# Expert layer: bias folded into the weights through a constant added to each normalised value, and the choice of experts made for two batches at once

### Which function is being tuned?

```python
def _L0_ffn_ref(x, router_w, router_b, expert_w, expert_b):
    B, N, D, C, E, K = (8, 8192, 128, 128, 8, 2)
    router_probs = jax.nn.softmax(x @ router_w + router_b, axis=-1)
    top_p, top_i = jax.lax.top_k(router_probs, K)
    top_p = top_p / jnp.sum(top_p, axis=-1, keepdims=True)
    expert_out = jnp.einsum('bnd,edc->bnec', x, expert_w) + expert_b
    gathered = jnp.take_along_axis(expert_out, top_i[..., None], axis=2)
    return jnp.einsum('bnk,bnkc->bnc', top_p, gathered)
...
x = x + _L0_conv_ref(_ln_c(x), ...)      # windowed attention, 4x192x128x128
t = _to_tokens(x)                        # 98304 tokens of 128 values
t = t + _L0_ffn_ref(_ln_t(t), L0_ffn_router_w, L0_ffn_router_b, L0_ffn_expert_w, L0_ffn_expert_b)
```

### Which lines change?

The normalised value of each token gets 1.0 added in all its 128 elements, within the shift that ScalarE applies anyway. For each expert output and each router output a constant is added to its column of weights: (bias minus the sum of the column) / 128. Since a normalised token sums to zero, the product of the shifted token and the shifted weights is the old product plus the bias. The two bias matmuls of each tile and their rows are gone, and the router's bias is no longer added on VectorE. The sums of the columns are made once, with matmuls against ones.

The choice is made for two batches at once: 14 steps on 128x128 tiles for every two batches in place of 16 steps on 128x64 tiles for each batch, two of them in a slot, beside weighings 0 and 2. All preparing jobs get leads that are ten slots longer. In the diff the removed lines of the steps of the choice are left out; they stand in the listing above.

```diff
@@ -138,7 +138,7 @@
     done(pool.tensor_scalar(diff, diff, 0.25, eps, ALU.mult, ALU.add))
 
 
-def rstd(pool, done, settle, tmp, scale_out, shift_out, minus_half):
+def rstd(pool, done, settle, tmp, scale_out, shift_out, minus_half, more=0.0):
 
     total, diff, spread = tmp
     settle()
@@ -146,7 +146,7 @@
     settle()
     done(pool.tensor_tensor(spread, total, scale_out, ALU.mult))
     settle(True)
-    return pool.tensor_scalar(shift_out, spread, -0.5, 0.0, ALU.mult, ALU.add)
+    return pool.tensor_scalar(shift_out, spread, -0.5, more, ALU.mult, ALU.add)
 
 
 def attention(nc, x, wq, wk, wv, gamma, beta, x2, turns=TURNS):
@@ -959,17 +959,21 @@
 
 
 
-AUX_JOBS = (("turn0", 10), ("turn1", 10), ("logits", 7))
+
+CONSTANT = 1.0
+
+
+
+AUX_JOBS = (("turn0", 20), ("turn1", 20), ("logits", 17))
 LEAD = dict(AUX_JOBS)
-CHOOSE_LEAD, CHOOSE_STEPS = 7, 16
-GAP_LEAD = 5
-STATS_LEADS = ((25, (0, 1, 2, 3)), (24, (4, 5, 6, 7)))
-SCALES_LEAD = 21
-NORM_LEADS = ((15, (0, 1, 2)), (14, (3, 4, 5)), (13, (6, 7)))
-BIAS_ROWS = (0, 32, 64)
-FIRST = -25
+CHOOSE_LEAD, CHOOSE_STEPS, STEPS_A_SLOT = 8, 14, 2
+TWO = 2 * TILES
+GAP_LEAD = 4
+STATS_LEADS = ((35, (0, 1, 2, 3)), (34, (4, 5, 6, 7)))
+SCALES_LEAD = 31
+NORM_LEADS = ((25, (0, 1, 2)), (24, (3, 4, 5)), (23, (6, 7)))
+FIRST = -35
 LOADS_AHEAD = 5
-GATE_STEPS = 16
 MOE_STEPS_A_TURN = RING * (TILES + RSTD_STEPS)
 
 
@@ -1024,82 +1028,85 @@
         r_raw = sb("r_raw", [D, E])
         r_parts = sb("r_parts", [D, 2 * E], F32R)
         r_bias = sb("r_bias", [TILE, E])
-        b_raw = sb("b_raw", [128, E * D])
-        b_rest = sb("b_rest", [128, E * D])
-        b_part = sb("b_part", [128, E * D], F32R)
-        b_rows = sb("b_rows", [128, E * D], F32R)
-        b_one = sb("b_one", [128, TILE], F32R)
+        b_raw = sb("b_raw", [D, E * D])
+        ones = sb("ones2", [D, D])
+        e_sum = sb("e_sum", [D, E * D])
+        r_sum = sb("r_sum", [D, E])
         ident = sb("ident2", [128, 128])
-        number = sb("number", [TILE, TILES, E])
+        number = sb("number", [TILE, TWO, E])
         minus_half = sb("minus_half2", [TILE, TILES])
         counts = sb("counts", [TILE, 2, TILES, 6])
         stat_tmp = sb("stat_tmp", [TILE, 3, TILES])
         t_scale = sb("t_scale", [TILE, 2, 2, TILES])
-        logits = sb("logits", [TILE, TILES, E])
-        top = sb("top", [TILE, TOP, TILES])
-        top_no = sb("top_no", [TILE, TOP, TILES])
-        equal = sb("equal", [TILE, TILES, E])
-        gap = sb("gap", [TILE, 4, TILES])
-        gate2 = sb("gate2", [TILE, TILES])
-        chosen = sb("chosen", [TILE, TOP, TILES, E])
-        gate = sb("gate", [TILE, RING // 2, TILES, E])
+        logits = sb("logits", [TILE, TWO, E])
+        top = sb("top", [TILE, TOP, TWO])
+        top_no = sb("top_no", [TILE, TOP, TWO])
+        equal = sb("equal", [TILE, TWO, E])
+        gap = sb("gap", [TILE, 4, TWO])
+        chosen = sb("chosen", [TILE, TOP, TWO, E])
+        gate = sb("gate", [TILE, RING // 2, TWO, E])
 
         ps_y = [[ctx.enter_context(nc.psum_tensor(f"ps_y{i}{j}", [TILE, 512], F32)) for j in range(2)]
                 for i in range(YBANKS)]
         ps_a = [ctx.enter_context(nc.psum_tensor(f"ps_a{i}", [128, 512], F32)) for i in range(AUX)]
 
 
-        set_in, set_const, set_step = sem("set_in"), sem("set_const"), sem("set_step")
+        set_in, set_const, set_step, summed_up = sem("set_in"), sem("set_const"), sem("set_step"), sem("summed_up")
         with nc.Block() as block:
             @block.sync
             def _(sp):
-                sp.wait_ge(set_const, 7)
-                n = 0
                 with nc.allow_non_contiguous_dma(reason="router weights, once"):
                     sp.dma_start(e_raw, expert_w.rearrange("e d c -> d e c")).then_inc(set_in, 16)
                     sp.dma_start(r_raw[:], router_w).then_inc(set_in, 16)
                     sp.dma_start(r_bias[:], router_b.unsqueeze(0).broadcast_to([TILE, E])).then_inc(set_in, 16)
-                    n += 3
-                    for r in BIAS_ROWS:
-                        sp.dma_start(b_raw[r:r + 1, :], expert_b.rearrange("(a e) d -> a (e d)", a=1)
-                                     ).then_inc(set_in, 16)
-                        n += 1
-                sp.wait_ge(set_in, 16 * n)
+                    sp.dma_start(b_raw[:], expert_b.rearrange("(a e) d -> a (e d)", a=1).broadcast_to([D, E * D])
+                                 ).then_inc(set_in, 16)
+                sp.wait_ge(set_in, 16 * 4)
 
             @block.gpsimd
             def _(pool):
                 pool.memset(ident[:], 0.0).then_inc(set_const, 1)
                 pool.memset(minus_half[:], -0.5).then_inc(set_const, 1)
-                pool.memset(b_raw[:], 0.0).then_inc(set_const, 1)
-                pool.memset(b_rows[:].bitcast(F32), 0.0).then_inc(set_const, 1)
-                pool.memset(b_one[:].bitcast(F32), 0.0).then_inc(set_const, 1)
-                pool.wait_ge(set_const, 5)
+                pool.memset(ones[:], 1.0).then_inc(set_const, 1)
+                pool.wait_ge(set_const, 3)
                 pool.affine_select(out=ident[:], in_=ident[:], compare_op=ALU.not_equal, fill=1.0, base=0,
                                    pattern=[[-1, 128]], channel_multiplier=1).then_inc(set_const, 1)
                 for e in range(E):
                     last = pool.memset(number[:, :, e:e + 1], float(e - E))
                 last.then_inc(set_const, 1)
 
+            @block.tensor
+            def _(pe):
+                pe.wait_ge(set_const, 3)
+                pe.wait_ge(set_in, 16 * 4)
+                flat = e_raw.rearrange("p e w -> p (e w)")
+                for b in range(2):
+                    pe.matmul(ps_y[0][b][:], ones[:], flat[:, b * 512:(b + 1) * 512], start=True, stop=True)
+                pe.matmul(ps_a[0][:, 0:E], ones[:], r_raw[:], start=True, stop=True).then_inc(summed_up, 1)
+
             @block.vector
             def _(dve):
-                dve.wait_ge(set_in, 16 * (3 + len(BIAS_ROWS)))
-                dve.wait_ge(set_const, 7)
-                for r in BIAS_ROWS:
-                    dve.memset(b_one[r:r + 1, :].bitcast(F32), 1.0)
-                hi, mid, lo = (slice(r, r + 1) for r in BIAS_ROWS)
+                dve.wait_ge(set_in, 16 * 4)
+                dve.wait_ge(set_const, 5)
+                dve.wait_ge(summed_up, 1)
+                for b in range(2):
+                    cols = slice(b * 512, (b + 1) * 512)
+                    dve.scalar_tensor_tensor(out=e_sum[:, cols], in0=ps_y[0][b][:], scalar=-CONSTANT, in1=b_raw[:, cols],
+                                             op0=ALU.mult, op1=ALU.add)
+                dve.scalar_tensor_tensor(out=r_sum[:], in0=ps_a[0][:, 0:E], scalar=-CONSTANT, in1=r_bias[:],
+                                         op0=ALU.mult, op1=ALU.add).then_inc(set_step, 1)
+                dve.wait_ge(set_step, 1)
+                e_flat = e_raw.rearrange("p e w -> p (e w)")
+                dve.scalar_tensor_tensor(out=e_flat, in0=e_sum[:], scalar=1.0 / (D * CONSTANT), in1=e_flat,
+                                         op0=ALU.mult, op1=ALU.add)
+                dve.scalar_tensor_tensor(out=r_raw[:], in0=r_sum[:], scalar=1.0 / (D * CONSTANT), in1=r_raw[:],
+                                         op0=ALU.mult, op1=ALU.add).then_inc(set_step, 1)
+                dve.wait_ge(set_step, 2)
                 dve.tensor_copy(e_hi[:], e_raw)
-                dve.tensor_copy(r_parts[:, 0:E], r_raw[:])
-                dve.tensor_copy(b_rows[hi, :], b_raw[hi, :])
-                dve.tensor_copy(b_part[:], b_raw[:]).then_inc(set_step, 1)
-                dve.wait_ge(set_step, 1)
+                dve.tensor_copy(r_parts[:, 0:E], r_raw[:]).then_inc(set_step, 1)
+                dve.wait_ge(set_step, 3)
                 dve.tensor_tensor(e_lo[:], e_raw, e_hi[:].bitcast(F32), ALU.subtract)
                 dve.tensor_tensor(r_parts[:, E:2 * E], r_raw[:], r_parts[:, 0:E].bitcast(F32), ALU.subtract)
-                dve.tensor_tensor(b_rest[:], b_raw[:], b_part[:].bitcast(F32), ALU.subtract).then_inc(set_step, 1)
-                dve.wait_ge(set_step, 2)
-                dve.tensor_copy(b_rows[mid, :], b_rest[mid, :])
-                dve.tensor_copy(b_part[:], b_rest[:]).then_inc(set_step, 1)
-                dve.wait_ge(set_step, 3)
-                dve.tensor_tensor(b_rows[lo, :], b_rest[lo, :], b_part[lo, :].bitcast(F32), ALU.subtract)
 
 
         t_landed = [sem(f"t_landed{i}") for i in range(RING)]
@@ -1117,6 +1124,7 @@
         summed = [sem(f"summed{i}") for i in range(PAIRS)]
         moe_step = sem("moe_step")
         gate_step = sem("gate_step")
+        logits_half = sem("logits_half")
         sum_step = sem("sum_step")
         out_stored = [sem(f"out_stored{i}") for i in range(2)]
 
@@ -1201,14 +1209,12 @@
                     wait(pe, dve_read[y], before)
                     wait(pe, act_read[y], before)
```

(160 more changed lines are left out.)

### What did one profiled run look like?

One profiled execution on the slowest core, in us unless ns is written; L12 is line 12 of the kernel. 1 busy time (PEld: TensorE's weight loads), 2 busy tenths in 40 slices (PEclk: granted clock), 3 DMA queues, 4 the chain that ended last, 5 costly groups with the idle time before them and its releaser, 6 DMA issues. The chain is left out here.

```text
span 5523.3 us, 143004 instructions
## 1 busy us (share of the span) xinstructions
PE 5132.6 (93%) x39981; PEld 3952.9 (72%) x39981; DVE 4030.5 (73%) x9968; ACT 3781.1 (68%) x8436; POOL 3396.4 (61%) x6621
## 2 busy tenths in 40 slices
PE   4999999999999999999998999996999999999999
PEld 3766676666666666676676766764888888888887
DVE  4666666666666666666666666665999999999998
ACT  3767666666676676676676766764777777777777
POOL 5555554555555555555555555555888888888888
PEclk9999999999999999999999999997999999999999
DMA  3665665665666665665665666663111111111111
GB/s 78 154 160 149 154 159 148 155 156 151 156 153 153 156 156 149 157 156 150 154 156 148 152 158 152 155 155 109 59 62 60 62 62 59 59 62 60 62 62 58
DMA packets 363706, 678.70 MB, mean 123 GB/s; under 512 B 91103, under 2 KB 130267, under 8 KB 362910
## 3 DMA queue, kind: packets, MB, share of 16 engines
q1 hardware_dynamic: 355110, 667.85, 45.9%
q10 hardware_dynamic: 7800, 2.01, 0.2%
HBM read 172.05 MB, written 108.53 MB: 51 GB/s over the span
## 5 line engine op out<-in xcount | busy, mean ns | idle before, releaser
L684 DVE TENSOR_REDUCE neg_max<-ps_s 128x4 f32<-128x1024 f32 x975 | 1190.5, 1221 | 638.3 <-PE ps_s L384 635.5
L529 ACT ACTIVATE prob<-ps_t 128x1024 f32<-128x1024 f32 x972 | 994.8, 1023 | 645.1 <-PE ps_t L400 636.3
L1267 ACT ACTIVATE scaled<-ps_y,gate 128x128 f32<-128x128 f32 x3072 | 875.0, 375 | 431.1 <-PE ps_y L1209 418.8
L421 PE MATMUL ps_o<-prob,v_sb 128*32 128x256 f32 x7776 | 1030.7, 386 | 15.7 <-ACT prob L529 15.7
L384 PE MATMUL ps_s<-st 96*128 96x256 f32 x3900 | 684.3, 299 | 175.2 <-DMA st<-nat 105.3
L1401 DVE SCALAR_TENSOR_TENSOR part<-ps_y,gate,part 128x128 f32<-128x128 f32 x2304 | 790.5, 343 | 31.9
L384 PEld LDWEIGHTS ps_s<-st 96*128 96x128 f32 x3900 | 554.4, 198 | 266.7 <-DMA st<-nat 127.8
L400 PE MATMUL ps_t<-st 97*128 97x256 f32 x3888 | 671.3, 296 | 21.3 <-DMA st<-max_rows 21.1
L421 PE MATMUL ps_r<-prob,ones 128*32 128x256 f32 x5184 | 688.1, 386 | 0.0
L400 PEld LDWEIGHTS ps_t<-st 97*128 97x128 f32 x3888 | 562.4, 194 | 142.7 <-ACT prob L529 74.1
L421 PEld LDWEIGHTS ps_o<-prob,v_sb 128*32 128x32 f32 x7776 | 367.8, 109 | 386.9 <-issue 95.6
(11 more groups left out here) (178 smaller groups left out, 12210.2 us busy)
## 6 DMA issues: line engine op xcount, KB each, us to landing
st<-nat SPq DMA_DIRECT2D x3936, 96.0 KB, 2.2
t_in<-mixed SPq DMA_DIRECT2D x101, 512.0 KB, 3.6
out_dram<-t_out SPq DMA_DIRECT2D x192, 256.0 KB, 2.1
y<-in_x_dram SPq DMA_DIRECT2D x152, 256.0 KB, 2.7
acc<-in_x_dram SPq DMA_DIRECT2D x148, 256.0 KB, 3.0
mixed<-acc SPq DMA_DIRECT2D x111, 256.0 KB, 2.3
mixed<-acc SPq DMA_DIRECT2D x185, 128.0 KB, 2.4
y<-in_x_dram SPq DMA_DIRECT2D x304, 64.0 KB, 2.6
```

The source lines that it names most:

```text
L421: mm = pe.matmul(bank[first:first + HD, cols], left, prob[:, h, half * SEQ:(half + 1) * SEQ], start=(half == 0), stop=(half == 1), tile_po ...
L529: act.activation(prob[:, 2 * pair:2 * pair + 2, :].rearrange("p h s -> p (h s)"), ps_t[:], ACT.Exp, scale=SCALE).then_inc(exp_done, 1)
L684: dve.tensor_reduce(neg_max[:, k % 2, 4 * pair:4 * pair + 4], ps_s[:].rearrange("p (a t) -> p a t", a=4), AX.X, ALU.max, negate=True).then ...
L1267: last = act.activation(scaled[:, p, slot % 2, e - ON_DVE, :], ps_y[y][1][:, (e - ON_DVE) * D:(e - ON_DVE + 1) * D], ACT.Copy, scale=gate[ ...
```

### How long did it take before?

| What | Value |
|---|---|
| time before, median of 3 | 5504.74 us (5494.27 to 5504.76) |
| profiled execution, its own time | 5525.05 us |
| its span | 5523.3 us |
| TensorE busy | 5132.6 us, 93% |
| VectorE busy | 4030.5 us, 73% |
| ScalarE busy | 3781.1 us, 68% |
| GpSimd busy | 3396.4 us, 61% |
| mean granted TensorE clock | 0.976 |

### What did the forecast say?

TensorE bounds the expert stage before, VectorE after: 15.9 us less about 0.4 plus 0.5 to 1 is 16.5 a batch, 86 us less over 96 batches, about 5 given back. Forecast 5425 us, between 5355 and 5500.

### What happened to the run time?

The kernel now needs 1.6% less time.

| Kernel | Median, us | Range, us |
|---|---|---|
| before | 5504.75 | 5494.27 to 5509.26 |
| after | 5416.09 | 5412.04 to 5425.08 |

The ratio is 0.9844 (95% interval 0.9824 to 0.9864), 89 us less. The forecast was 5425 us, between 5355 and 5500.

What follows compares the result with a forecast made beforehand.

Steps and rivals of the forecast that it cites:

- TensorE set the pace before: Expert stage: TensorE, never idle for long, sets the pace at 17.39 us for a batch of eight tiles.
- TensorE's gain would not be seen whole: Expert stage: 3.7 us a batch come off TensorE, but VectorE becomes the limit at 16.5 us, 0.9 us less.
- Less waiting of the choice for GpSimd: Choice on VectorE: half as many costly operations, so waits for GpSimd fall from about 1.4 us a batch to 1.0.
- The sum: Expert-stage batch: VectorE's 15.9 us, less about 0.4 of waits and choice, plus 0.5 to 1 of latency and loop ends: 16.5.
- The loop ends: VectorE's idle time in the expert stage, 1.5 us a batch, can be used except some 0.5 at loop ends.
- Run-up and preparation: The longer run-up and the new weight preparation give back about 5 us.
- The way to the other side: Expert stage: GpSimd holds up wider choice operations and delays loads; 17.5 us a batch, about 5520 us; slower had chance 0.08.

Runs made afterwards that it cites:

- The fold alone: The kernel before with the bias folded into the weights and no bias matmuls, keeping its own choice for each batch and its leads: 5426.92 us, ratio 0.9831.

### Why was the prediction right, and where a step of it missed?

The main cause: the bias matmuls were on the path, since TensorE set the pace of the expert stage, and only about a quarter of their time could be won, as VectorE was almost as slow. The fold alone, with the old choice and the old leads, took 0.9831 (0.9811 to 0.9852) of the time before; the whole change took 0.9844 (0.9824 to 0.9864). The choice for two batches with its longer leads added nothing measurable.

**TensorE set the pace before.** The prediction said that a batch took 17.4 us by TensorE's own work. Right: TensorE was busy 396 of 400 us. With two matmuls of zeros put back where the bias matmuls had been, the changed kernel took 1.0051 (1.0032 to 1.0070) of the time before: all of the gain was lost.

**TensorE's gain would not be seen whole.** It said that 3.7 us a batch come off TensorE but that VectorE becomes the limit at 16.5 us. Right in place, and close in size: six batches (one pass of the loop) went from 105.8 to 99.8 us, 16.6 us each. The start was 17.6 and not 17.4 us, as the 17.4 left out the ends of the loop while the 16.5 had them in, so 1.0 us a batch was won and not 0.9. Two runs show that VectorE's order sets the pace now. With two more matmuls taken from every tile the ratio was 0.9824 (0.9808 to 0.9840), no clear change, and TensorE's waits for VectorE grew from 83.0 to 188.5 us in 1,000. With VectorE's choice left out the ratio fell to 0.9695 (0.9679 to 0.9711).

**Less waiting of the choice for GpSimd.** It put the choice's waits for GpSimd at 1.4 us a batch before and 1.0 after, and counted that difference as part of the gain. The size is right: taking from each operation's mean that of its kind when alone (0.21 us at 128x64, 0.28 at 128x128, 0.17 for the narrow ones) leaves 1.5 and 1.0 us a batch, which is an estimate. That it gains time is the step that failed. With the fold alone these waits came to 1.4 us a batch, VectorE was busy 94% of the time, and the batch took 16.75 us all the same. The new choice spares VectorE some 0.4 us of work a batch against that, but shortens the batch by only 0.1. The likely reason, seen in the trace and not tested alone, is unevenness: all of the choice now lies beside one batch of each two. In the changed kernel batches with it take 17.1 to 18.0 us, and TensorE waits for VectorE in them. The others, where no loop end falls in them, take 14.2 us or 15.7 to 16.0: of 26 such batches from 4000 to 5300 us, 9 were long. In the 8 us around the start of each long one (3 before, 5 after) TensorE's granted clock was 0.58 to 0.61, in the 17 short ones 0.83 to 1.00, and in the long ones alone VectorE waited 0.6 to 0.8 us for TensorE and 0.7 to 0.9 for the high part, which comes after TensorE's transposes. One long batch and one short one (PE, PEld, DVE, ACT, POOL, granted clock 0.88 and 1.00, DMA share, GB/s):

```profile
4246.10:4262.00 15.90, 15.90 (x76) 13.23 (x75) 13.57 (x46) 12.43 (x41) 12.79 (x22) 0.88 0.21 67
4279.30:4293.50 14.20, 13.96 (x73) 11.31 (x72) 13.42 (x45) 12.26 (x41) 12.27 (x21) 1.00 0.22 75
```

and the changed kernel's waits, 4200 to 5200 us:

```profile
DVE t_lo L1372 <- ACT t_hi L1256: 9.3, 11, 0.9
DVE part L1391 <- PE ps_y L1215: 5.7, 11, 0.8
```

These are 15.0 us in 1,000, an estimated 0.25 us a batch, of the size of what is missing. With the fold alone the waits for the high part came to 1.7 us, and outside the loop ends none for TensorE was longer than 0.2 us. There is a second new wait: the choice ends less than two tiles ahead of the first that needs its gates, and ScalarE waited 73.4 us in 1,000 for them (28 times, up to 2.8 us), where with the fold alone no such wait shows. Whether that one costs time wasn't tested.

**The sum.** It was VectorE's busy time of 15.9 us a batch, less 0.4, plus 0.5 to 1 of latency and loop ends; those bounds give 16.0 to 16.5, and the forecast took the upper one. Over whole passes of the loop VectorE was busy 16.2 us a batch before (0.917 of 17.64) and 15.4 after (0.923 of 16.63), 0.8 less and not 0.4, and its other time went from 1.5 to 1.3 us, more than the 0.5 to 1 allowed. So the start was 0.3 us too low, the saving 0.4 too small and the other time 0.3 too short; they nearly cancel, and that the sum came out within 0.1 us is in part luck. With the fold alone VectorE was busy 15.8 us and idle for 0.9: there more of the gain comes from its idle time (0.5 us) than from its work (0.4), and the change's own choice takes 0.4 more from the work and gives 0.3 back to the idle time. The loop ends were sized right: 30.0 us in 1,000, 0.5 us a batch.

**Run-up and preparation.** It gave back 5 us for these. Measured were 11.1: from one of attention's last stores to the expert stage's first the kernel before took 60.2 us and the changed one 71.3. With the fold alone, which has the new preparation of the weights but the old leads, it was 58.4. So all of it belongs to the choice for two batches and the leads of 35 slots in place of 25 that it came with: more batches are prepared before the first tile is weighed. From the stage's first store to its last 98.0 us were won; less 11.1 that is 87, and 89 were measured.

**The way to the other side.** It was that GpSimd holds up the wider operations so long that nothing is gained, and the loads come late. This didn't come, but it is near: with one matmul of zeros put back for each tile, which leaves TensorE at an estimated 15.5 us of work in a batch of 17.15, the ratio rose to 0.9922 and half of the gain was lost. Two of the comparisons took 850 and 530 ns there in place of 521 and 360. No wait for a load shows in either kernel, so the longer leads' earlier need of the loads cost nothing.

VectorE's waits for GpSimd don't come from the instruction's form. With every two-operand operation of the changed kernel's choice rewritten as `scalar_tensor_tensor`, an addition of 16 elements took 1.16 us on VectorE and ended with GpSimd's 1.29 us addition beside it. The means of this addition and of a 128x128 one were 1202 and 844 ns, where they had been 1182 and 846, and the ratio was 0.9842. The weighings, which read PSUM and one operand in SBUF, had a mean of 343 ns before and 346 after and with the rewritten choice, and the reductions of the changed kernel's choice one of 273 to 276. The Trainium skill states the rule in "SBUF — State Buffer", section "Who interferes with whom": a VectorE instruction with two inputs in SBUF contends with a GpSimd instruction that reads SBUF, and one in a mode that uses both ports does too; in such a mode whichever issues first has the shared ports for its whole length and the other blocks; `tensor_reduce` never contends on this chip. By that rule the rewritten choice could not have been faster, and the trace agrees (1202 ns for the rewritten addition, 1182 as it was).

What stays open: how much of VectorE's waits for GpSimd, 1.0 us a batch, is on the path, and how much the lower clock and the late gates cost. No run took away one of these alone.

### What carries over to other kernels?

Before work is taken from the engine that sets the pace, add up the second engine's order with its latencies: of 3.7 us a batch taken from TensorE, one was won, because VectorE's order, with its idle time, needed 16.6 of the 17.6. Once it is the second engine that limits, its evenness counts as well as its sum: work saved by gathering it into every other round was given back, as far as the trace shows, by rounds of 14 to 16 and of 17 to 18 us, and by a longer run-up. On VectorE, keep small operations on SBUF operands away from GpSimd's long ones, since writing them as `scalar_tensor_tensor` gained nothing; ask how many there are, and beside what they run.

### What did the runs show of the hardware that was not expected?

TensorE's granted clock fell with its load. In the expert stage it was 1.00 before, 0.94 after, and 0.83 with two more matmuls of a tile left out. A mean that lies between the two levels (1.2 and 2.4 GHz) is a mix of stretches. One of them begins a little after TensorE had waited 2.87 us at a loop end of the changed kernel (start, duration, two matmuls each):

```profile
4415.65 0.73 PE L1215 MATMUL ps_y<-e_hi,t_hi 128*128 128x512 f32 x2 [2.87 <-DVE part L1391]
4416.21 0.62 PE L1215 MATMUL ps_y<-e_lo,t_hi 128*128 128x512 f32 x2
...
4418.08 1.05 PE L1215 MATMUL ps_y<-e_lo,t_hi 128*128 128x512 f32 x2
```

In the changed kernel a stretch like this held up VectorE, though VectorE sets the pace there. At the low clock the six matmuls of a tile took 2.44 us from start to start (4247.50 to 4249.94), while VectorE can weigh a tile in 1.42 us where nothing else lies between. It caught up and stood for 0.80 us, and 4 us later for 0.75 us until the high part came:

```profile
4247.50 1.05 PE L1215 MATMUL ps_y<-e_hi,t_hi 128*128 128x512 f32 x2
4248.35 1.05 PE L1215 MATMUL ps_y<-e_lo,t_hi 128*128 128x512 f32 x2
4249.20 0.89 PE L1215 MATMUL ps_y<-e_hi,t_lo 128*128 128x512 f32 x2
```

```profile
4250.22 0.35 DVE L1391 SCALAR_TENSOR_TENSOR part<-ps_y,gate,t_in 128x128 f32<-128x128 f32 x1 [0.80 <-PE ps_y L1215]
...
4254.55 0.69 DVE L1372 TENSOR_TENSOR t_lo<-ps_a,t_hi 128x512 fp32r<-128x512 f32 x1 [0.75 <-ACT t_hi L1256]
```

That batch took 15.9 us and the next without the choice 14.2. With two more matmuls of each tile left out the clock was lower still, yet the ratio was 0.9824: four matmuls take an estimated 1.7 us at the low clock (twice 0.85, the step between the starts above), and VectorE's waits for the high part fell to 5.4 us in 1,000, its waits for TensorE to 8 of 3.0 us, all at loop ends.

The loop ends themselves were a surprise: VectorE stood for 3 us at each of them with nothing that the profile shows to wait for (30.0 us at 10 loop ends after, 26.5 at 9 before). Before, about half of it was hidden behind TensorE: a pass took 105.8 us, where six batches of 17.39 make 104.3, so 1.5 us of the 3 showed. Whether it can be had back now that VectorE sets the pace was not tried.
